# Experts' choice with tokens on partitions and 32-wide one-hots, the order of DMA issues in the routed part, and the later-key mask of the attention heads on GpSimd

**Trace summary.** One profiled execution on the slowest core, in us unless ns is written; L12 is line 12 of the kernel. 1 busy time (PEld: TensorE's weight loads), 2 busy tenths in 40 slices (PEclk: granted clock), 3 DMA queues, 4 the chain that ended last, 5 costly groups with the idle time before them and its releaser, 6 DMA issues. The chain is left out here.

```text
span 2047.7 us, 31477 instructions
## 1 busy us (share of the span) xinstructions
PE 1712.8 (84%) x10315; PEld 1180.7 (58%) x10316; DVE 1176.8 (57%) x2170; ACT 891.0 (44%) x1648; POOL 564.4 (28%) x395
## 2 busy tenths in 40 slices
PE   5989999999778998789999765999988999823794
PEld 3347777777567997489999642333333333512583
DVE  5557787878553445411111164988877788758313
ACT  2477777776223333534444222266654656410111
POOL 0009999999501110033333203000000000000241
PEclk9889999999989999889999987799998999865697
DMA  2005565556341000557777506202010020020354
GB/s 76 3 11 114 118 120 116 122 113 124 72 161 52 0 0 13 184 157 212 236 217 210 162 9 221 57 2 56 2 46 13 2 57 2 1 83 0 119 164 128
DMA packets 90868, 182.01 MB, mean 89 GB/s; under 512 B 12706, under 2 KB 51964, under 8 KB 85228
## 3 DMA queue, kind: packets, MB, share of 16 engines
q1 hardware_dynamic: 64956, 136.70, 21.0%
q0 software_dynamic: 25792, 43.79, 12.0%
HBM read 120.06 MB, written 31.03 MB: 74 GB/s over the span
## 5 line engine op out<-in xcount | busy, mean ns | idle before, releaser
L1962 DVE TENSOR_REDUCE heads_partial<-heads_round 128x1 f32<-128x401 f32 (+11 forms) x715 | 370.0, 575 | 91.6 <-PE heads_round L1864 40.2
L590 POOL TENSOR_TENSOR mamba_read<-mamba_state,mamba_c_all 128x1024 f32<-128x1024 f32 x128 | 323.9, 2740 | 156.9 <-DVE mamba_state L570 155.1
L1946 ACT ACTIVATE heads_probs<-heads_scores 128x1024 f32<-128x1024 f32 (+4 forms) x296 | 260.3, 918 | 217.6 <-PE heads_scores L1896 108.7
L570 DVE TENSOR_TENSOR_SCAN mamba_state<-mamba_decay,mamba_a_log,mamba_ring 128x512 f32<-128x512 f32 x192 | 230.9, 1261 | 57.9 <-ACT mamba_decay L533 32.9
L1864 PE MATMUL heads_round<-heads_k,heads_q 96*128 96x401 bf16 (+11 forms) x715 | 229.3, 363 | 27.9 <-DVEq L1977 16.3
L533 ACT ACTIVATE mamba_decay<-mamba_dt,mamba_rate 128x512 f32<-128x512 f32 x256 | 184.3, 720 | 104.7 <-DVE mamba_state L570 100.4
L477 PEld LDWEIGHTS mamba_ring<-mamba_diag_b,mamba_x 128*128 128x128 f32 x1536 | 180.0, 192 | 26.3 <-issue 21.7
L1864 PEld LDWEIGHTS heads_round<-heads_k,heads_q 96*128 96x128 bf16 x715 | 63.6, 99 | 216.2 <-DVE heads_partial L1962 154.2
L477 PE MATMUL mamba_ring<-mamba_diag_b,mamba_x 128*128 128x128 f32 x1536 | 181.2, 275 | 2.2 <-issue 2.2
L1893 PE MATMUL heads_scores<-heads_q,heads_k 99*128 99x512 bf16 (+4 forms) x592 | 171.6, 360 | 5.0 <-issue 5.0
L489 PE MATMUL mamba_y_ps<-mamba_read,ident 128*128 128x512 f32 x288 | 137.9, 601 | 32.2 <-POOL mamba_read L590 32.2
(11 more groups left out here) (448 smaller groups left out, 2758.1 us busy)
## 6 DMA issues: line engine op xcount, KB each, us to landing
route_W<-in_L_ffn_W_dram SPq DMA_DIRECT2D x39, 1024.0 KB
mamba_inner<-mamba_read POOLq DMA_DIRECT2D x56, 512.0 KB, 5.4
mamba_c_all<-mamba_spread SPq DMA_DIRECT2D x64, 256.0 KB, 3.2
heads_q<-heads_q SPq DMA_DIRECT2D x20, 384.0 KB, 5.9
heads_k<-heads_k SPq DMA_DIRECT2D x20, 300.2 KB, 9.0
route_b<-in_L_ffn_b_dram SPq DMA_DIRECT2D x39, 128.0 KB, 3.2
choice_W<-in_L_ffn_W1T_dram SPq DMA_DIRECT2D x8, 512.0 KB, 3.7
choice_W<-in_L_ffn_W3T_dram SPq DMA_DIRECT2D x8, 512.0 KB, 4.6
```

The lines of the kernel that those rows point to most:

```text
L570: nc.vector.tensor_tensor_scan(state[p % STATES][:, u % PAIR, :], decay[u % DECAYS][:], ring[:, slot_of_unit[u] % RING, :], carry[:, n, m: ...
L590: nc.gpsimd.tensor_tensor(read[p % READS][:], state[p % STATES][:], c_all[k % 2][:].unsqueeze(1).broadcast_to([P, PAIR, C]), ALU.mult).the ...
L1946: nc.scalar.activation(probs[u % 2][0:m, 2 * p:2 * p + 2, c:512], scores[p][0:m, :, c:512], ACT.Exp, scale=SCALE).then_inc(probs_ready, 1)
L1962: V.reduce_max(partial[:, j * GT + t, c:c + 1], source[:, 0:size], AX_X).then_inc(piece_done, 1)
```

**Timings so far.**

| what | value |
|---|---|
| median of 3 runs | 2046.61 us (2044.84 to 2046.8) |
| the profiled execution: its own time | 2049.41 us |
| the profiled execution: its span | 2047.7 us |
| TensorE busy (matmuls) | 1712.8 us, 84% |
| VectorE busy | 1176.8 us, 57% |
| ScalarE busy | 891.0 us, 44% |
| GpSimd busy | 564.4 us, 28% |
| choice to its token list, 1800 to 1912 us: TensorE / VectorE busy, granted clock | 44.0 / 89.0 us, 0.55 |
| experts and end, 1912 to 2048 us: the same | 91.5 / 27.6 us, 0.86 |
| heads, 1380 to 1485 us: the same | 101.9 / 88.4 us, 1.00 |
| mask matmuls of the heads | 208 |
| GpSimd's copy of 128x768 numbers in the heads | 0.53 us |

**Reference program.**

```python
x = _layernorm(x + mamba(x))                       # L0 attention
x = _layernorm(x + attend(x, ctx, ctx))            # L0 cross attention
x = _layernorm(x + two_of_8_experts(x))            # L0 ffn, here "route"
x = _layernorm(x + self_attention(x))              # L1, here "one"
# L1 cross attention, here "heads": 16 heads of 16, keys from ctx, a later key than the query is masked
scores = jnp.einsum('bhqd,bhkd->bhqk', qh, kh) / np.sqrt(D_HEAD)
mask = jnp.triu(jnp.ones((T, Tk), dtype=bool), k=1)
attn = jax.nn.softmax(jnp.where(mask, -jnp.inf, scores), axis=-1)
...
# L1 ffn, here "choice": 8 experts, each takes the 256 tokens that score highest with it
scores = (x_flat @ Wg.T).T
top_vals, token_idx = jax.lax.top_k(scores, capacity)          # capacity 256 of 2048
token_w = jax.nn.softmax(top_vals, axis=-1)
xg = x_flat[token_idx]
h = jax.nn.silu(jnp.einsum('eic,ehc->eih', xg, W1)) * jnp.einsum('eic,ehc->eih', xg, W3)
y = jnp.einsum('eih,ech->eic', h, W2) * token_w[..., None]
out = jnp.zeros_like(x_flat).at[token_idx.reshape(-1)].add(y.reshape(-1, c))
```

**Patch.** The passes of the choice lose their decoding steps and do part of the key's arithmetic while TensorE counts. After them the scores, turned to tokens on partitions between the passes, are compared with the found level; matmuls with a triangle and with ones give ranks and counts, and the slot of a token is written as 8 highs times 32 lows, whose one-hots are made by a few wide instructions and multiplied by 32 matmuls. The shares are appended to the rows in memory (264 numbers a row, not 256), the first two experts' weights are loaded and their rows fetched in the same block, and the experts' loop on TensorE is unrolled. In the heads, the mask matmuls of the scores give way to GpSimd, which writes zeros over the later keys in the exponentials, and TensorE's mixing waits for it; the stores of queries 4 to 7, the output weights and the values are issued in the block of the heads instead of the one ahead. In the routed part the loads of the first experts are issued among the stores of the values, the statistics of the returned rows are taken inside its own block, and the small weights of the next block are loaded earlier.

```diff
+                        if n in (FIRST_W, KT - 1):
+                            h = int(n == KT - 1)
+                            sp.wait_ge(expert_ready, 1)
+                            load_W1(sp, h, h)
+                            load_b2(sp, h, h)
                     for h in range(V_BUFS):
...
                             cut_keys(k - 3)
+                    for g in range(GROUPS):
+                        dve.wait_ge(rows_back[g], 16)
+                        for t in range(g * GT, (g + 1) * GT):
+                            tile_stats(nc, constants, X, t).then_inc(stats_left, 1)
...
-                        for at, part, many in QUERY_RUNS:
-                            sp.dma_start(q_dram[o * P:(o + 1) * P, at:at + many, c:c + 512],
-                                         parts[n % B][:, part:part + many, :]).then_inc(parts_stored[n % B], 16)
-                        if n == B - 1:
-                            for h in range(B):
-                                sp.wait_ge(parts_stored[h], len(QUERY_RUNS) * 16)
-                            load_queries(sp, 0, 0)
-                    sp.dma_start(w_o[:], w_oT).then_inc(w_o_loaded, 16)
-                    sp.dma_start(values[:, 0:KT - 1, :], v_dram[:, 0:KT - 1, :]).then_inc(values_loaded, 16)
-                    sp.dma_start(values[0:ksize[-1], KT - 1, :], v_dram[0:ksize[-1], KT - 1, :]).then_inc(values_loaded, 16)
+                        store_queries(sp, n)
+                    for h in range(B):
+                        sp.wait_ge(parts_stored[h], len(QUERY_RUNS) * 16)
+                    load_queries(sp, 0, 0)
...
+                    sp.dma_start(values[:, 0:KT - 1, :], v_dram[:, 0:KT - 1, :]).then_inc(values_loaded, 16)
+                    sp.dma_start(values[0:ksize[-1], KT - 1, :], v_dram[0:ksize[-1], KT - 1, :]).then_inc(values_loaded, 16)
+                    for n in range(len(parts), 2 * len(parts)):
+                        store_queries(sp, n)
...
+                            pool.wait_ge(values_free, quad + 2)
+                            copy_values(quad + 1, (quad + 1) % 2)
+                        for u in diagonal:
+                            g, k = units[u]
+                            c = (k - g * GT) * P
+                            m = ksize[k]
+                            pool.wait_ge(probs_ready, quad * (2 * U) + (2 * u + 2 + 2))
+                            block_of = probs[u % 2][0:m, :, c:c + P]
+                            nc.gpsimd.affine_select(out=block_of, in_=block_of, compare_op=ALU.is_ge, fill=0.0, base=0,
+                                                    pattern=[[0, QUAD], [1, P]], channel_multiplier=-1).then_inc(later_cleared, 1)
                     pool.wait_ge(values_ready, 2 * QUADS)
...
-                                        if diag:
-                                            last = nc.tensor.matmul(scores[p][0:m, e, c:c + P], ident_b[:, 0:m], laterT[:],
-                                                                    start=False, stop=True)
...
+                                    if u in diagonal:
+                                        pe.wait_ge(later_cleared, quad * len(diagonal) + (diagonal.index(u) + 1))
...
                     sp.dma_start(wg[:], w["WgT"]).then_inc(loaded, 16)
-                    sp.dma_start(rows_in.rearrange("(t p) d -> p t d", p=P), X[:]).then_inc(rows_stored, 16)
-                    sp.dma_start(rows_out.rearrange("(t p) d -> p t d", p=P), X[:]).then_inc(rows_stored, 16)
+                    sp.dma_start(rows_in.rearrange("(t p) d -> p t d", p=P)[:, :, 0:D], X[:]).then_inc(rows_stored, 16)
+                    sp.dma_start(rows_out.rearrange("(t p) d -> p t d", p=P), X[:]).then_inc(rows_out_stored, 16)
+                    load(sp, 0, 0)
+                    load(sp, 1, 1)
+                    sp.wait_ge(shares_ready, 1)
+                    sp.dma_start(rows_in.rearrange("(t p) d -> p t d", p=P)[:, :, D:D + E], share_of[:]).then_inc(shares_stored, 16)
 
...
+                    pool.wait_ge(rows_stored, 16)
+                    pool.wait_ge(shares_stored, 16)
+                    pool.wait_ge(token_ready, 1)
+                    fetch(0)
+                    fetch(1)
...
+                    pe.wait_ge(found_ready, 1)
+                    nc.tensor.transpose(found_ps, found_all[:].bitcast(F32), ident[:]).then_inc(found_turned, 1)
+                    pe.wait_ge(marks_ready, 2)
+                    pe.wait_ge(made, 8)
                     for t in range(TILES):
-                        for e in range(E):
-                            m = t * E + e
-                            pe.wait_ge(hot_ready, m + 1)
-                            for c in range(CB):
-                                last = nc.tensor.matmul(info_ps[:, e * CB + c, :], hot[m % 4][:, c * P:(c + 1) * P], info[:, t, e, :],
-                                                        start=(m == 0 and c == 0), stop=(m == TILES * E - 1 and c == CB - 1),
-                                                        skip_group_check=True)
-                            last.then_inc(hot_used, 1)
+                        nc.tensor.matmul(count_ps, ones[:], marks[:, t, 0, :], start=(t == 0), stop=(t == TILES - 1))
+                    nc.tensor.matmul(prefix_ps, before[:], marks[:], start=True, stop=False)
+                    for t in range(TILES - 1):
+                        last = nc.tensor.matmul(prefix_ps[:, t + 1:], ones[:], marks[:, t:t + 1].broadcast_to([P, TILES - 1 - t, 2, E]),
+                                                start=False, stop=(t == TILES - 2))
+                    last.then_inc(counted, 1)
...
+                    nc.tensor.matmul(sum_ps, ones_f[:], masked[:], start=True, stop=True).then_inc(summed, 1)
+                    pe.wait_ge(tiles_ready, 1)
+                    pe.wait_ge(places_ready, 1)
+                    for t in range(TILES):
+                        if t % PT == 0:
+                            pe.wait_ge(low_ready, t // PT + 1)
+                        for g in range(E // QUAD):
+                            es = slice(g * QUAD, (g + 1) * QUAD)
+                            last = nc.tensor.matmul(slot_ps[:, g].rearrange("p a c q v -> p (a c q v)"),
+                                                    hot_low[:, t, es, :].rearrange("p e l -> p (e l)"),
+                                                    info[:, t, es, :, :].rearrange("p e h v -> p (e h v)"),
+                                                    start=(t == 0 and g == 0), stop=(t == TILES - 1 and g == E // QUAD - 1),
+                                                    skip_group_check=True)
...
+                        link(V.tensor_tensor(to[:], mask[:], cand[:], ALU.bitwise_xor))
+
+                    decode(bits)
+                    for c in range(4):
+                        dve.wait_ge(scores_kept, c + 1)
+                        link(V.tensor_reduce(top4[:, c:c + 1], scores[:, c * 512:(c + 1) * 512], AX_X, ALU.max))
...
                     for n in range(PASSES):
-                        shift = 32 - BITS * (n + 1)
-                        link(V.scalar_tensor_tensor(out=cand[:], in0=step_i[:], scalar=shift, in1=key[:],
-                                                    op0=ALU.logical_shift_left, op1=ALU.bitwise_or))
-                        link(V.tensor_tensor(cand[:], cand[:], unused[:], ALU.bitwise_or))
-                        decode()
                         link(V.tensor_scalar(flags[:], scores[:], bits[:].bitcast(F32), 0.0, ALU.is_ge, ALU.add, accum_out=count[:]))
-                        V.tensor_scalar(enough[:], count[:], CAP - 0.5, step_pos[:], ALU.is_gt, ALU.mult).then_inc(enough_ready, 1)
+                        V.tensor_scalar(enough[:], count[:], CAP - 0.5, worth[:, n:n + 1], ALU.is_gt, ALU.mult).then_inc(enough_ready, 1)
+                        if n == 0:
+                            V.tensor_reduce(top[:], top4[:], AX_X, ALU.max).then_inc(top_ready, 1)
+                        elif n + 1 < PASSES:
+                            if n >= 2:
+                                link(V.tensor_tensor(key[n % 2][:], nibble[:], key[(n - 1) % 2][:], ALU.bitwise_xor))
+                            link(V.tensor_tensor(ahead[:], key[n % 2][:], steps[:, n + 1:n + 2], ALU.bitwise_xor))
+                        else:
+                            link(V.tensor_tensor(key[n % 2][:], nibble[:], key[(n - 1) % 2][:], ALU.bitwise_xor))
                         dve.wait_ge(nibble_ready, n + 1)
                         link(V.tensor_copy(nibble[:], nib_ps[:, 0:1]))
-                        link(V.scalar_tensor_tensor(out=key[:], in0=nibble[:], scalar=shift, in1=key[:],
-                                                    op0=ALU.logical_shift_left, op1=ALU.bitwise_or))
-                    link(V.tensor_copy(cand[:], key[:]))
-                    decode()
-                    link(V.tensor_copy(found[:], bits[:].bitcast(F32)))
-
```

(118 more changed lines are left out.)

218 lines of the change are left out of this document (118 added, 100 removed).

**Effect.** Faster: a run takes 3.9% less time than it did.

The kernel after takes 1968.2 us (1965.99 to 1969.3, four runs), the kernel before, run beside it, 2046.7 us (2044.84 to 2049.77): a ratio of 0.9614, with a 95% interval of 0.9597 to 0.963, 78.5 us less. The profiled execution took 1967.69 us, its span is 1966.0 us, 81.7 us less than that of before.

The account below looks back on a forecast made before the run. It took VectorE, almost without a gap until the token list, to set the pace in the choice. Choice 55 less, stores 6, mask 3 and routed part 6 summed to 70 less: 1977 us, between 1960 and 1997 with 8 in 10.

Parts of the forecast that it names:

- The list itself: Choice, last pass to token list: 62 us of one-hots, scans and sweeps replaced by 19, so 43 us less.
- the eleven small steps: Choice, VectorE's small instructions between last pass and token list: 3 us in all, 0.3 each with the hand-over.
- the six wide ones: Choice, VectorE's wide instructions before the token list: 7 us in all, at 1.2 us for one of 1024 numbers.
- the matmuls for ranks and counts: Choice, after the last pass: matmuls for the ranks at the low clock, 4 us.
- The passes: Choice, its passes: about 0.75 us less each and the first starting 4 us earlier, 10 us less.
- Weights and rows fetched ahead: Token list to first hidden product: loading and fetching in the choice's block take perhaps 2 us from 20.7.
- The stores ahead of the heads: Ahead of the heads: block no longer held by SyncE's stores and values until 1266.7 us, 6 us less.
- The mask: Heads: 208 mask matmuls hold TensorE 12 us, but VectorE is slower at group-start diagonals and mixing awaits GpSimd; 3 us less.
- The routed part: Routed part: value stores not held by the first expert's number, statistics taken as rows return, 6 us less.
- The strongest way to a slower time: Heads' diagonals: 52 units each waiting 3 us for GpSimd's zeros lose 156 us, giving 2133; slower by over 0.2%: 0.03.

**Why the prediction was right, and where its sizes were off.**

**The main cause.** The kernel became faster mainly because the choice of experts gets its token list sooner: with the new choice alone the kernel took 1995.54 us against 2050.2 us, 56 of the 79 us. Ahead of the list VectorE works almost without a gap and nothing of the experts can start, so every microsecond taken from its chain is taken from the end. From the last pass to the list it was 61.7 us and is 17.7. Of these 44 us, 28 were sweeps over 2048 numbers that became instructions of 128, and 17 were the one-hots.

**The list itself: 62 us replaced by an estimated 19.** Right. The estimate was added up from one price for a small instruction (0.3 us with the hand-over) and one for a wide one (1.2 us for 1024 numbers); the eleven small steps took 3.3 us, the six wide ones 7.7 us with what stands between them, and the matmuls for ranks and counts 2.5 us of waiting where 4 were set down. The Trainium skill, in "VectorE: DVE Perf Modes", section "The TRN2 errata — SBUF-src ops pay a fixed extra latency per instruction", gives (N + 151) / 0.96 ns for an fp32 addition of two tensors; the traces agree with it for comparisons whose operands are repeated by broadcasting, with 0.69 us for 512 numbers and 1.2 us for 1024 in four of five instructions (the fifth took 1.5). With one-hots of 64 lows, not 32, each of the four wide instructions took 2.3 us, not 1.2, and the list came 2.0 us later: it is the count of numbers that is paid for once the instructions are wide.

**The passes: 0.75 us less each and a start 4 us earlier, 10 in sum.** Right: 5.5 us less in the eight passes and 4.3 us less ahead of the first, 9.8 in sum. Of seven small instructions of about 0.19 us that stood in each pass's chain, five left it or moved under TensorE's count; a pass takes 3.34 us where it took 4.23, and only the first keeps its decoding.

**Weights and rows fetched ahead: 2 us.** Near, and partly by luck. With the first weights and rows fetched only in the next block, the first hidden product came 22.3 us behind the list, and 19.8 us with them ahead. Of these 2.4 us, 1.1 are the fetch, which starts sooner. Another 1.0 lies in the first gate product, which ran at a granted clock of 0.56 against 0.66 and took between 5.3 and 6.2 us in three kernels with the transfers ahead and between 5.7 and 6.7 in five without. No wait for the weights shows with them ahead or without: the product waited for the turned rows in both.

**The stores ahead of the heads: 6 us.** Right in mechanism and near in size. The block had ended with SyncE's issues at 1266.7 us, 10 us behind VectorE. Moved alone, these issues made the kernel 7.4 us faster (2.9 to 11.9), and the trace shows the first greatest score 4.5 us sooner. Not all of the 10 us could be had, since the first queries still have to land: with the issues moved alone VectorE waits 7.1 us for them and TensorE's first scores, where it waited 11.6. The Trainium skill, in "Perfetto Trace Analysis", section "What "DMA-bound" means", says that the window shown on an issuing engine's track is the making of descriptors, not the moving of data; this trace agrees, as each of the first query loads after the change occupies SyncE for 0.3 to 0.4 us, while such loads land 5.4 us after their issue (the median of 20). So it was the making of the issues, 8.8 us for twelve stores, that held the block before, and not their landing: the block ended at 1267.6 and the last of the stores landed at 1271.4.

**The mask: 12 us of TensorE gone, 3 us of time.** Right that GpSimd would not be in the way: TensorE's mixing waits 1.2 us for it in sum. The cost was set too high: TensorE's busy time in the heads fell by 6.5 us with the mask by GpSimd alone (453.8 to 447.3) and by 6.9 in the whole change, not by 12. That most of the 12 would not count, since VectorE is the slower there, is therefore not shown. The 3 us of time were on the low side. With the mask by GpSimd alone the kernel took 2040.86 us against 2047.96, 8.0 us less by the ratio (4.7 to 11.5), while its trace shows only 3.2 us less in the heads, and that of the whole change 4.8. Six profiled executions with the mask matmuls took 483.7 to 489.1 us in the heads, the two without them 482.4 and 480.8. All three gains, 8.0, 3.2 and 4.8 us, lie above the 3 us; which is nearest stays open.

**The routed part: 6 us.** Low for the whole part. The traces show 11.5 us less between the normalisations at its two ends. The order of loads gives about 8 of them (the list 11.7 us sooner, as ScalarE waits at most 1.7 us for a free value buffer and not 11.8, less the 3.7 us by which the block then ends later, behind GpSimd's fetch of the first rows), and the kernel with this alone was 5.7 us faster (3.5 to 8.2). The statistics taken as the rows return give 1.5 us. The rest was not brought about by the change as far as the runs show: TensorE's first product of the part took 7.0 us after and 8.7 us both before and with the order of loads alone, the same work at a granted clock of 1.00 against 0.80. It took 7.0 us with only the mask changed too, where the routed part is as before, so such a gain comes and goes by itself.

**The strongest way to a slower time,** 3 us of waiting for GpSimd on each of 52 units, did not come: 1.2 us in all of them together.

So the terms that were mis-sized are the 3 us for the mask and the 6 us for the routed part. With the 8.0 us of the timing and about 7 us (5.7 by the timing, 1.5 by the traces) in their place the sum would have been 76 us and not 70, and the measured difference is 78.5. About 3 us more stand in the two profiled spans than the steps explain, where the choice's weights landed sooner (12.0 us from the normalisation, where it was 15.3); with the old choice and only the mask changed that stretch took 12.5 us as well, so it is no effect of the new choice.

**What to carry to other kernels.**

Where one engine runs without a gap ahead of a point that everything waits for, price the new chain instruction by instruction from the old trace; such a sum held to about 1 us in 44 here. A transfer that is issued in program order ahead of others can hold whole engines through a small ring of buffers or through a block's end: look for the engine that issues, and ask what of its list the next stage really needs. Expect part of such a gain back at the next wait, here 3.7 of 11.7 us. A matmul's price read from one place in a trace need not be what the engine saves when it goes: here 208 times 0.06 us were 12, and the busy time fell by 6.5 to 7.

**What was not expected of the hardware.**

The short one-hots are not cheaper by the number than the long ones. Before, 128 of 256 numbers took 25.2 us, 0.77 ns a number, as operations of one tensor with a scalar, in bfloat16; after, 1024 numbers with both operands broadcast took 1.2 us, 1.2 ns a number. The one-hots' gain is in the count: 4 times 1024 for the lows and twice 1024 for the highs are 6144 numbers a partition, where 128 times 256 were 32768.

TensorE's clock after an idle stretch differs between executions of the same work: the routed part's first product, 16 matmuls of 512 columns, took 8.72 us at a granted clock of 0.80 before and with the loads reordered alone, and 7.03 us at 1.00 after and with the mask changed alone, though the 32 transposes ahead of it, at 0.56 before and with the mask alone and at 0.72 after, were the same work too. Runs of one kernel spread with it: 21 of the kernel before on one chip lay between 2044.55 and 2053.69 us, more than any of the three smaller parts is worth. The ten fastest had a mean granted clock of 0.911 to 0.914, the eleven others 0.908 to 0.911.
